# Attention's walk laid out anew in a one-core ViT layer: two places for other work in a step, value products later, norms' operands in PSUM

## The chip, the cores and the metric

One Trainium2 chip, one core. The metric is device time in microseconds (us) of one execution of the whole kernel. Matmul runs on PE (its weight loads are shown as PEld), the others are DVE (VectorE), ACT (ScalarE), POOL (GpSimd) and SP (SyncE, which only issues DMAs here).

## What is computed

A transformer layer on 16 batches of 256 tokens, width 512, with a state-space token mixer in front. Cut to what matters here:

```
h = token_mixer(...)                      # [16, 256, 512]
x = layernorm(h)                          # (h - mean) / sqrt(var + 1e-5)
q = x @ Wq                                # 16 heads of 32 plain + 64 rotary columns
c = x @ Wdkv;  k_plain, v = c @ Wukv      # latent of 128
k_rot = x @ Wkr                           # one rotary key for all heads
q_rot, k_rot = rope(q_rot), rope(k_rot)
p = softmax(causal((q_plain @ k_plain.T + q_rot @ k_rot.T) / sqrt(96)))
h = h + (p @ v) @ Wo
h = h + gelu(layernorm(h) @ W1 + b1) @ W2 + b2
```

## The kernel before

The program has three parts, one after the other: `token_mixer`, `attention`, `feed_forward`. The change touches `attention` alone. There a token tile is 128 rows, so a batch has two (`TT`). Products that need fp32 accuracy are three float32r matmuls (high by high, high by low, low by high; helper `three`, L910 to L918), which is why a projection's result is copied out twice: ACT writes the rounded high part (`xt_hi`, `ck_hi`, `o_hi`), DVE the rest (`xt_lo`, `ck_lo`, `o_lo`).

The order of the work is written out by hand. `attention_order` (L535) builds one list, `ORDER`, of stages, and every engine walks the same list (`batches()`, L655) and does its own share of each stage, so the list is each engine's queue. One pass over the list is an **iteration**: heads 2 to 15 of batch b, heads 0 and 1 of batch b+1, the projections of batch b+1 and the output part of batch b-1. There are 18 iterations, from -1 to 16; 1 to 14 are complete. A pass is cut into **steps**; step s holds these stages of head pipelines, always in this order in the kernel before: REC of head s-3, S of head s-1, EXP of head s-2, then what the table `FILL` (L509) gives for the step, then, every fourth step, PV, then PT of head s-6. I write S9 for stage S of head 9, and a trailing number for parts of other stages.

- **S**: PE computes a head's causal scores into one of two banks (L993, L994; four matmul records), DVE adds the mask, scales and takes the negated row maxima (L894, called the max below). PE's S of head n waits for the max of head n-2.
- **EXP**: ACT, two activations with row sums (L794). **REC**: DVE takes reciprocals (L899), POOL multiplies the probabilities by them (L721).
- **PT**: PE transposes the probabilities (L1002); ACT or DVE copies them to `probs_t` (L800 for heads in the tuple `PT_ACT`, else L903). PT of head n waits for the copy of head n-2.
- **PV**: value products of four heads (L1011, 16 records), which wait for the copies of all four; then `o_hi` on ACT (L804) and `o_lo` on DVE (L906).
- **LNS, LNR, LNN** (first norm) and **LN2S, LN2R, LN2N** (second): DVE's statistics (L818 to L823), ACT's first guess of 1/sqrt by a logarithm and an exponential (L741, L743), then one Newton step in five dependent operations of 128x2 on DVE (`newton_step`, L829 to L837) and the normalising itself on POOL (L702). **XT, X2T**: PE transposes the normalised tile (L955), ACT and DVE copy it.
- **QR** (rotary queries, four parts; DVE's `rotate` L849, L850; POOL's `add_rope` L708; eight DMAs by SP), **QN** (plain queries, ACT L773, eight DMAs), **KR/KRX** (rotary key; POOL writes it for all heads, L730), **CKV** (latent), **KN** (plain keys, copied by ACT L778 and DVE L882, two copies each), **V**, **WO** (output projection; DVE adds it to `h_sb`, L888). A name with a slash is the first half of the matmuls of that stage.

XT, CKV, KR, QN, QR, KN, V, WO and X2T write into two `shared` banks in turn. PE may begin such a stage only when the copies out of the stage that had the same bank before are done (`FREES`, L647).

Of the kernel before, what the change touches and what calls it, by code (L numbers as in the profile page):

```python
# [30 lines left out]
HEADS, DH, ROPE, LATENT = 16, 32, 64, 128  # L31
# [3 lines left out]
TT = SEQ // P  # L35
EPS = 1e-5
# [7 lines left out]
WO = WUV + HEADS * DH  # L44
# [44 lines left out]
def token_mixer(nc, c_parts, log_dt, log_w_real, w_imag, weights, whi, wlo, ident, mixed):  # L89
# [412 lines left out]
                    last.then_inc(half_done, 1)  # L502


PT_ACT = (0, 1, 2, 4, 8, 9, 12, 13, 14, 15)
PT_LAG = 5
EARLY = 3
STEPS = HEADS + PT_LAG + 2
FILL = {  # L509
    3: [("LOAD", 1, 0), ("WO/", -1, 0)],  # L510
    4: [("WO", -1, 0)],
    5: [("WO/", -1, 1), ("LNS", 1, 0)],
    6: [("WO", -1, 1), ("LN2S", -1, 0), ("LNR", 1, 0)],
    7: [("QR/", 0, 3), ("LNN", 1, 0), ("LN2R", -1, 0)],
    8: [("QR", 0, 3), ("LN2N", -1, 0)],
    9: [("XT", 1, 0)],
    10: [("XT", 1, 1)],
    11: [("X2T", -1, 0)],
    12: [("X2T", -1, 1)],
    13: [("QR/", 1, 0)],  # L520
    15: [("QR", 1, 0)],
    16: [("CKV", 1, 0)],
    17: [("KR", 1, 0)],
    18: [("QN/", 1, 0), ("KRX", 1, 0)],
    19: [("QN", 1, 0), ("V", 1, 0)],
    20: [("KN", 1, 0), ("QN/", 1, 1)],
    21: [("QN", 1, 1), ("V", 1, 1)],
    22: [("QR/", 1, 1)],
    STEPS: [("QR", 1, 1), ("KN", 1, 1)],
    STEPS + 1: [("QR/", 1, 2)],  # L530
    STEPS + 2: [("QR", 1, 2)],
}


def attention_order(fill):  # L535
    def head_stages(step, ahead):

        before, after = [], []
        if 1 <= step <= HEADS:
            before.append(("S", ahead, step - 1))  # L540
        if 2 <= step <= HEADS + 1:
            before.append(("EXP", ahead, step - 2))
        if 3 <= step <= HEADS + 2:
            before.insert(0, ("REC", ahead, step - 3))
        if step >= PT_LAG + 5 and (step - PT_LAG - 1) % 4 == 0:
            after.append(("PV", ahead, (step - PT_LAG - 1) // 4 - 1))
        if PT_LAG + 1 <= step <= HEADS + PT_LAG:
            after.append(("PT", ahead, step - PT_LAG - 1))
        return before, after

    order = []
    for step in range(EARLY, STEPS + EARLY):
        before, after = head_stages(step, 0) if step < STEPS else head_stages(step - STEPS, 1)
        order += before + fill.get(step, []) + after
    return order


# [4 lines left out]
def attention(nc, mixed, whi, wlo, ident, rope_tok, rope_feat, causal, h2_dram, x2_dram):  # L562

    with ExitStack() as ctx:
        def sb(name, shape, dt=F32):
            return ctx.enter_context(nc.sbuf_tensor(name, shape, dt))

        def bank(name, shape):
            return ctx.enter_context(nc.psum_tensor(name, shape, F32))

        def sem(name):
# [7 lines left out]
        h_sb = sb("h_sb", [P, 3, TT, DIM])  # L579
        xn = [sb(f"xn{j}", [P, TT, DIM]) for j in range(2)]  # L580
        stats = [sb(f"stats{j}", [P, TT, 6]) for j in range(2)]
        meanvar = [sb(f"meanvar{j}", [P, TT, 2]) for j in range(2)]
        lnt = [sb(f"lnt{j}", [P, 6, TT]) for j in range(2)]
        xt_hi = sb("xt_hi", [P, KD, SEQ], F32R)
        xt_lo = sb("xt_lo", [P, KD, SEQ], F32R)
        ck_hi = sb("ck_hi", [P, SEQ], F32R)
# [221 lines left out]
        def _(dve):  # L808
# [452 lines left out]
```

## Time and profile before

| | |
|---|---|
| runs | 1788.56, 1792.87, 1793.14 us (median 1792.87) |
| the profiled execution | 1789.97 us, span 1788.2 us |
| token mixer / attention / feed-forward, from the span's start | 0 to 183 / 183 to 1065 / 1065 to 1788 us |
| PE busy over the span | 1654.3 us (93%) |
| DVE, ACT, POOL busy | 812.5, 761.9, 661.1 us |

PE's busy time counts a matmul to its modelled end, so start-to-start distances tell more than it does of how fast PE goes on. The granted clock is given as a share of full speed (1.00 is 2.4 GHz, 0.50 is 1.2 GHz).

### The profile page before, as it was taken

How to read it: one execution, taken by the hardware profiler on the slowest of the kernel's cores; microseconds unless marked ns; L12 is line 12 of the kernel's file. 1: busy time of each engine (PE TensorE's matmuls, PEld its weight loads, DVE VectorE, ACT ScalarE, POOL GpSimd, SP SyncE). 2: the span in 40 equal slices, each digit the busy share in tenths (PEclk: the TensorE clock that was granted, in tenths of full speed). 3: DMA queues.
4: the chain of work that ended last, by engine and by line, in shares of the span. 5: the costliest groups of instructions: out<-in, count | busy, mean ns of one | idle time of the engine just before them, and what ended most of it. 6: DMA issues, size and time to landing. Idle time of an engine off the chain costs nothing. (4 is left out here: it accounts for less than half of the span.)

```text
span 1788.2 us, 32933 instructions
## 1 busy us (share of the span) xinstructions
PE 1654.3 (93%) x11552; PEld 1431.1 (80%) x11552; DVE 812.5 (45%) x2378; ACT 761.9 (43%) x2054; POOL 661.1 (37%) x895
## 2 busy tenths in 40 slices
PE   1888799999999999999999959999999999999998
PEld 1888688888988888888888847888888888888886
DVE  8995456666555766655666532211111111111111
ACT  5762255555555555455555542323232323232321
POOL 2885344545444544444544439511111111111110
PEclk9999799999999999999999979999999999999999
DMA  1342211222221222221222133210101010101000
GB/s 53 113 145 101 69 45 51 61 65 60 66 57 51 64 63 63 63 59 49 66 63 70 46 116 119 76 65 10 60 14 56 18 52 22 48 23 47 23 23 24
DMA packets 101409, 104.69 MB, mean 59 GB/s; under 512 B 17056, under 2 KB 75296, under 8 KB 101280
## 3 DMA queue, kind: packets, MB, share of 16 engines
q1 hardware_dynamic: 83712, 89.40, 16.2%
q10 hardware_dynamic: 17568, 13.63, 2.6%
q8 instruction: 73, 1.20, 0.3%
q14 instruction: 56, 0.46, 0.1%
HBM read 44.24 MB, written 33.55 MB: 44 GB/s over the span
## 5 line engine op out<-in xcount | busy, mean ns | idle before, releaser
L1150 DVE TENSOR_TENSOR g_lo<-g_raw,g_hi 128x512 fp32r<-128x512 f32 x128 | 100.3, 783 | 543.5 <-ACT g_hi L1142 543.5
L1139 ACT ACTIVATE g_raw<-up_bank,b 128x512 f32<-128x512 f32 x128 | 88.0, 687 | 498.1 <-PE up_bank L1170 498.1
L916 PE MATMUL shared<-xt_hi,whi 128*128 128x256 f32 x896 | 278.8, 311 | 1.8 <-DVE xt_lo L866 1.5
L721 POOL TENSOR_SCALAR probs<-probs,recips 128x128 f32<-128x128 f32 (+1 forms) x512 | 210.1, 424 | 186.6 <-DVE recips L899 186.5
L794 ACT ACTIVATE probs<-probs,neg_max 128x128 f32<-128x128 f32 (+1 forms) x512 | 227.4, 447 | 108.9 <-DVE neg_max L894 108.0
L918 PE MATMUL shared<-xt_hi,wlo 128*128 128x256 f32 x896 | 250.8, 280 | 0.0
L917 PE MATMUL shared<-xt_lo,whi 128*128 128x256 f32 x896 | 250.4, 280 | 0.0
L1168 PE MATMUL up_bank<-x_hi,up_hi 128*128 128x512 f32 x512 | 201.6, 394 | 12.2 <-POOL up_lo L1119 11.4
L1170 PE MATMUL up_bank<-x_hi,up_lo 128*128 128x512 f32 x512 | 202.9, 396 | 0.0
L1180 PE MATMUL out_bank<-down_hi,g_hi 128*128 128x512 f32 x512 | 202.6, 396 | 0.0
L1181 PE MATMUL out_bank<-down_lo,g_hi 128*128 128x512 f32 x512 | 202.5, 396 | 0.0
L1182 PE MATMUL out_bank<-down_hi,g_lo 128*128 128x512 f32 x512 | 202.4, 395 | 0.0
L1169 PE MATMUL up_bank<-x_lo,up_hi 128*128 128x512 f32 x512 | 201.2, 393 | 0.0
L1103 POOL TENSOR_TENSOR x_lo<-x_raw,x_hi 128x512 fp32r<-128x512 f32 x28 | 35.3, 1292 | 422.5 <-ACT x_hi L1134 422.5
L916 PEld LDWEIGHTS shared<-xt_hi,whi 128*128 128x128 f32 x896 | 169.6, 189 | 14.3 <-DVE q_sin L850 6.5
L894 DVE CUSTOM_DVE_ANT_0 probs<-s_bank,mask 128x128 f32<-128x128 f32 (+1 forms) x512 | 160.3, 351 | 38.8 <-PE s_bank L994 36.0
L917 PEld LDWEIGHTS shared<-xt_lo,whi 128*128 128x128 f32 x896 | 169.8, 190 | 2.5
L499 PE MATMUL ypsum<-vt,wts 128*64 128x128 f32 x2048 | 121.0, 283 | 53.3 <-DVE wts L457 44.9
L708 POOL TENSOR_TENSOR q_cos<-q_cos,q_sin 128x512 f32<-128x512 f32 x64 | 82.0, 1282 | 238.7 <-DVE q_sin L850 238.7
L918 PEld LDWEIGHTS shared<-xt_hi,wlo 128*128 128x128 f32 x896 | 169.1, 189 | 0.0
L499 PEld LDWEIGHTS ypsum<-vt,wts 128*64 128x64 f32 x2048 | 119.0, 143 | 55.1 <-DVE wts L457 48.6
L994 PE MATMUL s_bank<-k_t,q_t 96*128 96x256 f32 x512 | 159.9, 395 | 0.0
(164 smaller groups left out, 3150.1 us busy)
## 6 DMA issues: line engine op xcount, KB each, us to landing
q_t<-q_cos SPq DMA_DIRECT2D x512, 32.0 KB, 1.9
mixed<-ystage SPq DMA_DIRECT2D x32, 256.0 KB, 2.4
q_t<-q_nope SPq DMA_DIRECT2D x256, 32.0 KB, 1.8
h_dram<-h_sb SPq DMA_DIRECT2D x16, 512.0 KB, 2.8
x_dram<-x_t SPq DMA_DIRECT2D x16, 512.0 KB, 3.3
x_raw<-x_dram SPq DMA_DIRECT2D x32, 256.0 KB, 5.7
res<-h_dram SPq DMA_DIRECT2D x8, 1024.0 KB, 5.7
out<-res SPq DMA_DIRECT2D x32, 256.0 KB, 2.1
```

The lines of the kernel that those rows point to most:

```text
L499: last = pe.matmul(ypsum[p][rows, e, :], wts[:, b, (r * TT + t) * HE + he, :], v[:, b, t * HE + he, :], start=s == 0 and r == 0, stop=s == ...
L721: ins = pool.tensor_scalar(probs[:, n % RING, cols], probs[:, n % RING, cols], recips[:, n, t:t + 1], 1.0, ALU.mult, ALU.mult)
L794: ins = act.activation(probs[:, n % RING, cols], probs[:, n % RING, cols], ACT.Exp, bias=neg_max[:, n, t:t + 1], scale=-1.0, accum_out=sum ...
L916: pe.matmul(out, lh, rh, start=first and n == 0, stop=False)
L917: pe.matmul(out, lh, rl, start=False, stop=False)
L918: last = pe.matmul(out, ll, rh, start=False, stop=final and n == len(pairs) - 1)
L1168: pe.matmul(up_bank[m % 2][:], up_hi[:, m, k, :], x_hi[:, k, :], start=k == 0, stop=False)
L1169: pe.matmul(up_bank[m % 2][:], up_hi[:, m, k, :], x_lo[:, k, :], start=False, stop=False)
L1170: last = pe.matmul(up_bank[m % 2][:], up_lo[:, m, k, :], x_hi[:, k, :], start=False, stop=k == KD - 1)
L1180: pe.matmul(out_bank[t][:], g_hi[:, m % G, rows], down_hi[:, m, :], start=m == 0, stop=False)
L1181: pe.matmul(out_bank[t][:], g_hi[:, m % G, rows], down_lo[:, m, :], start=False, stop=False)
L1182: last = pe.matmul(out_bank[t][:], g_lo[:, m % G, rows], down_hi[:, m, :], start=False, stop=m == NM - 1)
```

## The change

- `FILL` is a new table. Each step now has two lists: work ahead of PT and work behind it. Stages move to other steps: the second norm's LN2R and LN2N from steps 7 and 8 to step 11, X2T from 11 and 12 to 13 and 14, XT from 9 and 10 to 8 and 9, step 10 has no filling, both halves of QR part 0 stand in step 12, KN part 0 and part 1 in steps 19 and 20 with one PT between them, and S1 directly behind S0.
- PV is no longer placed by a rule but by the table, and each comes a step later against the copies that it needs: PV0 behind PT5 in step 11 (it was ahead of PT4 in step 10), PV1 in step 15, PV2 in step 20, PV3 in step 22.
- `PT_ACT`: the copies of heads 5, 6 and 7 go from DVE to ACT, and those of 8, 9 and 12 from ACT to DVE. Each engine has as many as before.
- LNN stands behind PT0 and ahead of LN2S in step 6 (it was in step 7).
- `meanvar` and the Newton step's scratch lie in a PSUM bank, `norm_bank`. The five operations stay five: the first is now (var + eps) times the guess, the second times the guess again; outputs that POOL reads stay in SBUF.

```diff
-PT_ACT = (0, 1, 2, 4, 8, 9, 12, 13, 14, 15)
+PT_ACT = (0, 1, 2, 4, 5, 6, 7, 13, 14, 15)
...
+    6: ([("WO", -1, 1), ("LNR", 1, 0)], [("LNN", 1, 0), ("LN2S", -1, 0)]),
+    7: ([("QR/", 0, 3)], [("QR", 0, 3)]),
+    8: ([], [("XT", 1, 0)]),
+    9: ([], [("XT", 1, 1)]),
+    11: ([("LN2R", -1, 0), ("LN2N", -1, 0)], [("PV", 0, 0)]),
+    12: ([], [("QR/", 1, 0), ("QR", 1, 0)]),
+    13: ([], [("KR", 1, 0), ("X2T", -1, 0)]),
...
+    18: ([], [("V", 1, 0)]),
+    19: ([("KN", 1, 0)], []),
+    20: ([("KN", 1, 1), ("PV", 0, 2), ("QN/", 1, 1)], []),
...
+        if 3 <= head <= HEADS + 2:
+            order.append(("REC", ahead, head - 3))
+        if 1 <= head <= HEADS:
+            order.append(("S", ahead, head - 1))
+        if 2 <= head <= HEADS + 1:
+            order.append(("EXP", ahead, head - 2))
+        order += middle
+        if PT_LAG + 1 <= head <= HEADS + PT_LAG:
+            order.append(("PT", ahead, head - PT_LAG - 1))
+        order += after
...
+        norm_bank = bank("norm_bank", [P, 2, 3, TT])
+        meanvar = [norm_bank[:, j, 0:2, :].rearrange("q x t -> q t x") for j in range(2)]
...
-                v, g, s, y, m = (lnt[j][:, k, :] for k in (0, 2, 3, 4, 5))
+                g, y, m = (lnt[j][:, k, :] for k in range(2, 5))
+                mean, var, s = (norm_bank[:, j, k, :] for k in range(3))
                 wait(dve, guess_ready[j], b, 2, 2)
-                dve.tensor_tensor(s, g, g, ALU.mult).then_inc(newton[j], 1)
+                dve.scalar_tensor_tensor(out=s, in0=var, scalar=EPS, in1=g, op0=ALU.add, op1=ALU.mult).then_inc(newton[j], 1)
                 wait(dve, newton[j], b, 5, 1)
-                dve.tensor_tensor(s, s, v, ALU.mult).then_inc(newton[j], 1)
+                dve.tensor_tensor(s, s, g, ALU.mult).then_inc(newton[j], 1)
                 wait(dve, newton[j], b, 5, 2)
                 dve.tensor_scalar(s, s, -0.5, 1.5, ALU.mult, ALU.add).then_inc(newton[j], 1)
                 wait(dve, newton[j], b, 5, 3)
-                dve.tensor_tensor(y, g, s, ALU.mult).then_inc(newton[j], 1)
+                dve.tensor_tensor(y, s, g, ALU.mult).then_inc(newton[j], 1)
```

Three places of the order, from the built programs. First **PE in steps 9 to 11 of a complete iteration**. Before, from S9 on (`xn` is the normalised tile, XT of part 1; the `pv_bank` rows are PV0):

```order
L993 MATMUL s_bank<-k_t,q_t 128x128 [waits max_ready,q_rope_in9]
L994 MATMUL s_bank<-k_t,q_t 128x256
L955 MATMUL shared<-ident,xn 128x128 [waits xn_ready0,rope_read]
L955 MATMUL shared<-ident,xn 128x128 x3
L1011 MATMUL pv_bank<-probs_t,v_sb 32x256 [waits v_ready,o_lo_ready,pt_dve,pt_act]
L1011 MATMUL pv_bank<-probs_t,v_sb 32x256 x3
L1011 MATMUL pv_bank<-probs_t,v_sb 32x128 x4
```

Now, from S9 on:

```order
L989 MATMUL s_bank<-k_t,q_t 128x128 [waits max_ready,q_rope_in9]
L990 MATMUL s_bank<-k_t,q_t 128x256
L998 MATMUL pt_bank<-ident,probs 128x128 [waits pt_dve,pt_act,norm_ready]
L998 MATMUL pt_bank<-ident,probs 128x128 x2
L989 MATMUL s_bank<-k_t,q_t 128x128 [waits max_ready,q_rope_in10]
L990 MATMUL s_bank<-k_t,q_t 128x256
L998 MATMUL pt_bank<-ident,probs 128x128 [waits pt_dve,pt_act,norm_ready]
L998 MATMUL pt_bank<-ident,probs 128x128 x2
L1007 MATMUL pv_bank<-probs_t,v_sb 32x256 [waits v_ready,o_lo_ready,pt_dve,pt_act]
```

Between the transposes of head 3 and PV0 there stood S9 and one XT; now XT of part 1, S9, PT4, S10 and PT5 stand there.

Second, **DVE from the rotation of QR part 3 to the copy of head 3** (L903 before, L899 now). Before, the second norm's Newton step lies between S7's max (L894, ahead of L849) and S8's:

```order
L849 TENSOR_TENSOR q_cos<-shared,cos_q 128x512
L850 TENSOR_TENSOR q_sin<-shared,sin_q 128x512
L829 TENSOR_TENSOR lnt<-lnt 128x2
L831 TENSOR_TENSOR lnt<-lnt 128x2
L833 TENSOR_SCALAR lnt<-lnt 128x2
L835 TENSOR_TENSOR lnt<-lnt 128x2
L837 SCALAR_TENSOR_TENSOR lnt<-meanvar,lnt 128x2
L899 RECIPROCAL recips<-sums 128x2
```

Now, the same stretch, from the rotation on; the Newton step of the second norm is gone from it (it follows S10's max in step 11), and the first norm's is done ahead of the rotation:

```order
L845 TENSOR_TENSOR q_cos<-shared,cos_q 128x512
L846 TENSOR_TENSOR q_sin<-shared,sin_q 128x512
L895 RECIPROCAL recips<-sums 128x2
L890 ISA probs,neg_max<-s_bank,mask 128x128
L890 ISA neg_max 128x1
L890 ISA probs,neg_max<-s_bank,mask 128x256
L890 ISA neg_max 128x1
L862 TENSOR_TENSOR xt_lo<-shared,xt_hi 128x4x128
L895 RECIPROCAL recips<-sums 128x2
```

Behind the rotation DVE now goes straight to S7's max, the first `xt_lo` part and S8's max; the copy of head 3 follows.

Third, **ACT in steps 16 to 20**, where V part 0 and both parts of KN now come close together. Now:

```order
L789 ACTIVATE probs,sums<-probs,neg_max 128x256
L779 ACTIVATE v_sb<-shared 128x512 [waits done_V]
L773 ACTIVATE k_t<-shared 32x2x256 [waits done_S,done_KN]
L773 ACTIVATE k_t<-shared 32x2x256
L795 ACTIVATE probs_t<-pt_bank 128x384 [waits done_PV,done_PT]
L773 ACTIVATE k_t<-shared 32x2x256 [waits done_S,done_KN]
L773 ACTIVATE k_t<-shared 32x2x256
L799 ACTIVATE o_hi<-pv_bank 128x256 [waits done_PV]
```

Before, from the same V copy on:

```order
L784 ACTIVATE v_sb<-shared 128x512 [waits done_V]
L800 ACTIVATE probs_t<-pt_bank 128x384 [waits done_PV,done_PT]
L778 ACTIVATE k_t<-shared 32x2x256 [waits done_S,done_KN]
L778 ACTIVATE k_t<-shared 32x2x256
L800 ACTIVATE probs_t<-pt_bank 128x384 [waits done_PV,done_PT]
L773 ACTIVATE q_nope<-shared 128x512 [waits q_nope_in1,done_QN]
```

Between the two pairs of key copies there is now one copy of a PT; before, the second pair came behind QN part 1, V part 1, two copies of PTs and one `o_hi`.

## Rows read from the trace of the kernel before

**Rows 1.** Windows of core 0: us, busy us (count) of PE, PEld, DVE, ACT, POOL, PEclk, DMA share, GB/s.

```profile
183.00:1065.00 882.00, 818.65 (x6432) 733.26 (x6432) 534.36 (x2061) 463.66 (x1522) 408.77 (x673) 0.97 0.21 60
```

**Rows 2.** Timeline, PE: first output projection of iterations 1 and 15; start us, us, operation.

```profile
262.86 0.59 PE L916 MATMUL shared<-whi,o_hi 128*128 128x512 f32 x1
...
1009.41 0.59 PE L916 MATMUL shared<-whi,o_hi 128*128 128x512 f32 x1
```

**Rows 3.** Waits of PE over the span: us in total, times, longest us.

```profile
PE pv_bank L1011 <- issue: 39.1, 18, 2.8
```

**Rows 4.** Timeline, PE in iteration 5, from XT0 to PV0 and the stage behind.

```profile
490.06 0.60 PE L955 MATMUL shared<-ident,xn 128*128 128x128 f32 x4
490.50 0.49 PE L1002 MATMUL pt_bank<-ident,probs 128*128 128x128 f32 x3
490.83 0.39 PE L993 MATMUL s_bank<-k_t,q_t 96*128 96x128 f32 x2
...
491.48 0.60 PE L955 MATMUL shared<-ident,xn 128*128 128x128 f32 x4
494.52 0.86 PE L1011 MATMUL pv_bank<-probs_t,v_sb 128*32 128x256 f32 x16 [2.44 <-issue]
495.31 0.55 PE L1002 MATMUL pt_bank<-ident,probs 128*128 128x128 f32 x3
```

**Rows 5.** Timeline, DVE in the same stretch.

```profile
485.32 1.29 DVE L818 BATCH_NORM_STATS2 stats<-h_sb 128x6 f32<-128x512 f32 x2
...
489.28 0.69 DVE L849 TENSOR_TENSOR q_cos<-shared,cos_q 128x512 f32<-128x512 f32 x1
...
490.48 0.17 DVE L829 TENSOR_TENSOR lnt<-lnt 128x2 f32<-128x2 f32 x1
...
491.13 1.22 DVE L833 TENSOR_SCALAR lnt<-lnt 128x2 f32<-128x2 f32 x1
...
493.27 0.69 DVE L866 TENSOR_TENSOR xt_lo<-shared,xt_hi 128x512 fp32r<-128x512 f32 x1
493.88 0.55 DVE L903 COPY probs_t<-pt_bank 128x384 f32<-128x384 f32 x1
494.34 0.16 DVE L899 RECIPROCAL recips<-sums 128x2 f32<-128x2 f32 x1
...
494.95 0.69 DVE L866 TENSOR_TENSOR xt_lo<-shared,xt_hi 128x512 fp32r<-128x512 f32 x1
```

**Rows 6.** Timeline, POOL in the same stretch.

```profile
491.06 1.27 POOL L708 TENSOR_TENSOR q_cos<-q_cos,q_sin 128x512 f32<-128x512 f32 x1
```

**Rows 7.** One line (duration ns min/median/max); then groups of DVE, 300:950 (busy us, mean ns, idle before).

```profile
L833 DVE TENSOR_SCALAR lnt<-lnt x32: 169/170/1224, 183.9 to 1051.9; 128x2 f32<-128x2 f32 x32
...
L882 DVE COPY k_t<-shared 32x512 f32<-32x512 f32 x50 | 34.6, 692 | 36.3 <-PE shared L918 35.6
```

**Rows 8.** Windows of 3.3 us: the first, one and the last of nine at half clock.

```profile
280.80:284.10 3.30, 3.30 (x24) 2.26 (x24) 1.49 (x7) 1.64 (x6) 2.14 (x6) 0.50 0.20 50
495.90:499.20 3.30, 3.30 (x14) 2.99 (x14) 1.63 (x8) 2.54 (x9) 0.88 (x3) 0.51 0.16 40
922.50:925.80 3.30, 3.30 (x15) 3.01 (x14) 1.61 (x7) 2.47 (x9) 0.95 (x3) 0.50 0.16 40
```

**Rows 9.** Timeline, PE: S0 and S1 of the next batch and what follows each.

```profile
525.71 0.39 PE L993 MATMUL s_bank<-k_t,q_t 96*128 96x128 f32 x2
...
526.54 0.38 PE L916 MATMUL shared<-xt_hi,whi 128*128 128x256 f32 x1
...
528.06 0.39 PE L993 MATMUL s_bank<-k_t,q_t 96*128 96x128 f32 x2
...
528.53 0.47 PE L916 MATMUL shared<-xt_hi,whi 128*128 128x256 f32 x1
```

**Rows 10.** Timeline, ACT: an EXP of head 7 and the copy behind it.

```profile
489.99 0.39 ACT L794 ACTIVATE probs<-probs,neg_max 128x128 f32<-128x128 f32 x1
...
490.87 0.58 ACT L762 ACTIVATE xt_hi<-shared 128x512 fp32r<-128x512 f32 x1
```

More of the change, by code:

```diff
@@ L509 @@
 FILL = {
[L510 to L531, printed above, removed]
+    3: ([("WO/", -1, 0)], [("LOAD", 1, 0)]),
+    4: ([("WO", -1, 0)], []),
+    5: ([("LNS", 1, 0)], [("WO/", -1, 1)]),
+    6: ([("WO", -1, 1), ("LNR", 1, 0)], [("LNN", 1, 0), ("LN2S", -1, 0)]),
+    7: ([("QR/", 0, 3)], [("QR", 0, 3)]),
+    8: ([], [("XT", 1, 0)]),
@@ new lines @@
+    9: ([], [("XT", 1, 1)]),
+    11: ([("LN2R", -1, 0), ("LN2N", -1, 0)], [("PV", 0, 0)]),
+    12: ([], [("QR/", 1, 0), ("QR", 1, 0)]),
+    13: ([], [("KR", 1, 0), ("X2T", -1, 0)]),
+    14: ([], [("X2T", -1, 1)]),
+    15: ([], [("CKV", 1, 0), ("PV", 0, 1), ("QN/", 1, 0)]),
+    16: ([], [("QN", 1, 0)]),
+    18: ([], [("V", 1, 0)]),
+    19: ([("KN", 1, 0)], []),
+    20: ([("KN", 1, 1), ("PV", 0, 2), ("QN/", 1, 1)], []),
+    21: ([("QN", 1, 1)], []),
+    22: ([("KRX", 1, 0), ("V", 1, 1), ("QR/", 1, 1)], [("PV", 0, 3)]),
@@ L532 @@
+    STEPS: ([], [("QR", 1, 1)]),
+    STEPS + 2: ([("QR/", 1, 2), ("QR", 1, 2)], []),
 }
 def attention_order(fill):
[L536 to L549, printed above, removed]
@@ L551, in attention_order @@
     order = []
     for step in range(EARLY, STEPS + EARLY):
-        before, after = head_stages(step, 0) if step < STEPS else head_stages(step - STEPS, 1)
-        order += before + fill.get(step, []) + after
+        head, ahead = (step, 0) if step < STEPS else (step - STEPS, 1)
+        middle, after = fill.get(step, ([], []))
+        if 3 <= head <= HEADS + 2:
+            order.append(("REC", ahead, head - 3))
+        if 1 <= head <= HEADS:
+            order.append(("S", ahead, head - 1))
@@ L581, in attention @@
         stats = [sb(f"stats{j}", [P, TT, 6]) for j in range(2)]
-        meanvar = [sb(f"meanvar{j}", [P, TT, 2]) for j in range(2)]
-        lnt = [sb(f"lnt{j}", [P, 6, TT]) for j in range(2)]
+        lnt = [sb(f"lnt{j}", [P, 5, TT]) for j in range(2)]
         xt_hi = sb("xt_hi", [P, KD, SEQ], F32R)
@@ L701, in normalise @@
                 for t in range(TT):
-                    pool.tensor_scalar(xn[j][:, t, :], h_sb[:, b % 3, t, :], lnt[j][:, 4, t:t + 1],
-                                       lnt[j][:, 5, t:t + 1], ALU.mult, ALU.add).then_inc(xn_ready[j], 1)
+                    pool.tensor_scalar(xn[j][:, t, :], h_sb[:, b % 3, t, :], lnt[j][:, 3, t:t + 1],
+                                       lnt[j][:, 4, t:t + 1], ALU.mult, ALU.add).then_inc(xn_ready[j], 1)
             def add_rope(b, n):
@@ L834, in newton_step @@
                 wait(dve, newton[j], b, 5, 3)
-                dve.tensor_tensor(y, g, s, ALU.mult).then_inc(newton[j], 1)
+                dve.tensor_tensor(y, s, g, ALU.mult).then_inc(newton[j], 1)
                 wait(dve, newton[j], b, 5, 4)
-                dve.scalar_tensor_tensor(out=m, in0=meanvar[j][:, :, 0], scalar=-1.0, in1=y,
+                dve.scalar_tensor_tensor(out=m, in0=mean, scalar=-1.0, in1=y,
                                          op0=ALU.mult, op1=ALU.mult).then_inc(newton[j], 1)
```

## The prediction

> **What bounds the kernel now.** I read first how the span divides, then PE's start-to-start distances in attention, and only then the engines that PE waits for. Attention is 882 us of the span, and PE is the busiest engine in it with 818.65 us [rows 1]. A complete iteration takes (1009.41 - 262.86)/14 = 53.3 us [rows 2]. PE's waits name one place: 39.1 us ahead of `pv_bank` products, 18 times, the longest 2.8 us [rows 3]. The timeline of PE shows it in one iteration. XT0 starts at 490.06 and the next stage 0.44 us later, PT takes 0.33 us, S 0.65 us. After XT1 at 491.48 the products of PV0 start only at 494.52: 3.04 us where 0.44 is the work, so **2.60 us are lost** [rows 4]. (The 2.44 us that the trace calls idle count from the modelled end.)
>
> Who was late? PV0 needs the copy of PT3, which DVE does. It started at 493.88 and took 0.55 us, to 494.43; PV0 starts 0.09 us later [rows 5]. PT3 itself was issued at 490.50. So DVE was 3 us behind. Going back along its queue: two rows of statistics at 485.32 (1.29 us), the rotation 489.28 to 490.48, then the second norm's Newton step, where one operation on 128x2 took 1.22 us, from 491.13 to 492.35. Only behind it came S8's max, then an `xt_lo` part at 493.27 and the copy [rows 5]. At 491.06 POOL had begun the addition of the rotary parts, 1.27 us, to 492.33 [rows 6]. The small operation ended when POOL's did. That is a wait on POOL, not work: over its 32 executions the same operation has a minimum of 169, a median of 170 and a maximum of 1224 ns [rows 7].
>
> The stall has a second price. The granted clock is 0.50 (1.2 GHz) for at least 3.3 us from 495.9 on, 1.4 us behind the start of PV0 in this iteration; there are nine such stretches in the complete iterations, the first at 280.8, the last at 922.5 [rows 8]. In each, PE does half the work: 1.65 us lost. Each lies right behind the long wait. In front of these stretches PE had stood for 2.6 us. A third loss: S0 of the next batch starts at 525.71, and the QR half behind it at 526.54, 0.83 us; behind S1 the same takes 528.53 - 528.06 = 0.47 us. 0.36 us go to the `shared` bank, which waits for the rotation of QR1, only one KN earlier [rows 9].
>
> **The change, part by part.**
>
> *PV0's stall.* Let 0 be the start of S7 on PE in step 8, which is the issue end of the second half of QR3. With the durations above PE would run S7 0.65, PT2 0.33, XT0 0.44, S8, PT3, XT1, then S9 and PT4, and reach S10 at 3.8, PV0 at 4.8 and S11 at 5.6. DVE in the new order has by then: rotation from 0.2, 1.20 us; S7's max 0.61; `xt_lo` 0.61; S8's max 0.61; copy of PT3 0.46; `xt_lo` 0.61; S9's max 0.61. (Rotation: 489.28 to 490.48; `xt_lo`: 493.27 to 493.88; copy: to 494.34; reciprocal and max together: 494.34 to 494.95 [rows 5].) S8's max, which S10 needs, ends at 3.2: 0.6 us early. The copy of PT3 ends at 3.7, a full 1.1 us ahead of PV0. S9's max ends at 4.9, 0.7 us ahead of S11. Handing over from engine to engine (0.1 to 0.2 us each) takes some of that. Is DVE free at 0? In step 6 it has the statistics (1.29 us and, as an estimate, 0.4 for the three small operations behind them) and now also the Newton step ahead of them; but step 7 has no Newton step and holds both halves of QR3, 1.52 us of PE each [rows 9]. From the end of WO1 to 0 PE needs 0.33 + 0.65 + 1.52 + 0.33 + 1.52 = 4.3 us; DVE needs the addition to `h_sb` (0.6 like `xt_lo`, an estimate), Newton (five times 0.2, an estimate from the 0.17 of rows 7 and a gap), statistics 1.7, S6's max 0.61: 3.9. It is just free. So the stall goes: 2.60 x 14 = **36.4 us**. The other four waits of the row are 39.1 - 14 x 2.44 = 4.9 us in the first and last iterations, where there is less work to put in between; I take half, **2.4 us**, with 0 and 4.9 as ends.
>
> *ACT, which gets PT5 to PT7.* An EXP with its two reads takes 0.88 us (489.99 to 490.87), an `xt_hi` copy at most 0.58 [rows 10]; for a PT copy, the guess and `o_hi` I take 0.45 each as an estimate between these rows. Steps 8 to 11 give ACT four EXPs, two `xt_hi`, three PT copies, the guess and `o_hi`: 3.5 + 1.1 + 5 x 0.45 = 6.9 us against PE's 5.6 until S11. It falls 1.3 us behind, but what PE needs of it then is the copy of PT4, for PT6 at 6.2. By the same count that is through at about 5 (three EXPs, two `xt_hi` and two copies), and step 12 then has two QR halves (3.0 us) to catch up in. I price it 0.
>
> *The half-clock stretches.* If what sets them off is PE's long wait, all nine go: 9 x 1.65 = **14.9 us**. Five of the fourteen long waits set off none, so there is no simple threshold in them, and the other end is 0. I take all, since each stretch follows that wait and none lies elsewhere in the complete iterations.
>
> *S1 behind S0.* The bank of QR part 2 was then last used by V1, long copied: 0.36 x 15 = **5.4 us** (ends 0 and 5.4).
>
> *Norms' operands in PSUM.* The five operations no longer take two SBUF inputs or SBUF in and out in the third one. The row shows that operation ending with POOL's [rows 5, 6]. The Trainium skill ("SBUF — State Buffer", the rules on the shared port pair) says that a VectorE operation in a two-port mode, or with two SBUF inputs, and a GpSimd operation exclude each other for the whole instruction; the trace agrees (1.22 us against 0.17). Against the change speaks the skill's "VectorE: DVE Perf Modes", the section on the errata of SBUF sources: 120 instead of 58 fixed cycles for a PSUM source, by which, as an estimate, five operations of about 65 ns more each would cost 0.3 us per norm. By the rows, the third operation costs between 0.17 and 1.22 us. In the new order a Newton step has 0.4 us to spare in step 6 and far more in step 11, so the sum takes 0.
>
> *V0, KN0, KN1 in steps 18 to 20.* Here KN1 needs V0's copy, and QN part 1 needs both of KN0's. From the end of QN0 PE has two PTs, V, KN, PT, KN, PV2: 3 x 0.33 + 3 x 0.76 (half of 1.52, six matmuls being half of a QR half's twelve [rows 9]) + 0.79 [rows 4] = 4.1 us until the matmuls of QN part 1. ACT copies QN0 and does EXP of head 15 (0.15 + 0.58 + 0.88 = 1.6 [rows 10]); DVE waits for that, then copies PT12 (0.46) and KN0, 2 x 0.69 [rows 7]: 3.5. ACT copies V (0.58) and its part of KN0, at DVE's price 1.38: 3.6. It fits, with 0.5 us.
>
> *Not moved:* the DMAs of QN and QR are issued behind the same copies, SP's queue keeps LN2S ahead of QR3, and POOL's broadcast of the rotary key (KRX) still stands between the additions of QR0 and QR1, so its queue is the same there.
>
> *Sum:* 36.4 + 2.4 + 14.9 + 5.4 = 59.1 us. Three places have margins of only 0.4 to 0.6 us, before the handing over; I allow 0.25 us per complete iteration for them, 3.5 us. Against the profiled execution: 1790.0 - 59.1 + 3.5 = 1734.4, say **1734 us**, 3.1% down. The median of the runs is 2.9 us over that execution, the lowest 1.4 under it.
>
> **The rivals.**
>
> *Partly given back* (chance 0.17). ACT or DVE becomes the bound in steps 8 to 11 or 18 to 20, with waits of 1 to 1.5 us per iteration, and some half-clock stretches stay. For it: the margins above. Against: ACT and DVE are busy only 464 and 534 of 882 us [rows 1]. 1734 + 14 x 1.25 + 4 x 1.65 = 1758 us.
>
> *The wait only moves* (0.03). PV0 behind PT5 meets an equally late copy. Against: DVE lost 1.2 us of its 3 to POOL alone, and the copy of PT3 stands two heads earlier than PV0. Only S1's 5.4 us are won: 1785 to 1790 us.
>
> *Slower by key copies* (0.03). The place is KN1, PV2 and QN part 1. If DVE and ACT come there late, nothing covers KN's copies: 2 x 2 x 0.69 = 2.8 us and V's 0.6, with two PT copies of 0.5 behind each other, 4.4 us per iteration; being longer than the wait at PV0, it keeps the nine slow stretches. 1734 + 14 x 4.4 + 14.9 = 1810 us. It begins at a lateness of 0.5 us, but makes the kernel slower only from 4 us per iteration, as that is what is won. Against it: behind step 17 neither engine has another head's work until S0, so a lateness of that size has no source in the rows.
>
> **How the numbers follow.** Forecast 0.77, the rivals 0.17, 0.03, 0.03. The range takes the forecast's own ends: lower, all 4.9 us of the outer waits and no allowance, and 5 us for details such as stage changes on PE, 1723; upper, the first rival, 1760. Differences under 0.3% (5 us) are about what a measurement of this kernel can tell from no change. Faster 0.94, same 0.03, slower 0.03.
>
> **What would show it.** PE's wait ahead of `pv_bank` in complete iterations gone, or under 0.3 us; no granted clock of 0.50 in the complete iterations; an iteration of 49.2 to 49.6 us; L829, the third Newton operation, near 0.2 us whatever POOL does; QR part 2 0.47 us behind S1's start. Wrong would be: a wait of PE over 0.5 us ahead of S10, S11 or the matmuls of QN part 1, or slow stretches that stay although no wait over 1 us does.

## The result, and the profile after

| | before | after |
|---|---|---|
| median | 1793.01 us (1788.56 to 1793.65, 4 runs) | 1739.51 us (1738.17 to 1740.93, 4 runs) |
| the profiled execution | 1789.97, span 1788.2 | 1740.93, span 1739.1 |

The ratio is 0.9707, 95% interval [0.9689, 0.9725]: 53.5 us or 2.9% faster, where the forecast of 1734 was a ratio of 1734.4/1789.97 = 0.9690.

The profile after, in the order of the rows of before. First the window that holds exactly the fourteen complete iterations (columns as in [rows 1]), between these two starts of the first output projection of iterations 1 and 15 (timeline, PE):

```profile
261.54:960.31 698.77, 698.77 (x5631) 633.13 (x5629) 442.33 (x1807) 401.32 (x1330) 357.25 (x588) 1.00 0.22 64
```

```profile
261.54 0.59 PE L912 MATMUL shared<-whi,o_hi 128*128 128x512 f32 x1
...
960.31 0.59 PE L912 MATMUL shared<-whi,o_hi 128*128 128x512 f32 x1
```

An iteration takes 698.77/14 = 49.91 us (53.3 in [rows 2]). PE is busy for all of it, and the granted clock is 1.00: there is neither a wait nor a stretch at half clock left in the complete iterations. So 746.55 - 698.77 = 47.8 of the 49.1 us between the two spans lie here.

PE's waits over the whole span (us, times, longest):

```profile
PE ypsum L499 <- DVE wts L457: 46.0, 4, 39.6
PE shared L951 <- POOL xn L697: 16.3, 3, 11.0
PE up_bank L1164 <- POOL up_lo L1115: 12.8, 2, 11.5
PE ypsum L499 <- ACT ystage L292: 8.0, 3, 3.4
PE ypsum L499 <- POOL vt L241: 2.6, 2, 1.3
PE s_bank L989 <- DMA q_t<-q_cos: 1.7, 1, 1.7
```

The line of [rows 3], 39.1 us ahead of `pv_bank`, is gone. What is left belongs to the token mixer, the feed-forward part and the first iterations.

PE in iteration 5, from XT0 to PV0 and PT6 (compare [rows 4]):

```profile
474.01 0.60 PE L951 MATMUL shared<-ident,xn 128*128 128x128 f32 x4
...
475.44 0.60 PE L951 MATMUL shared<-ident,xn 128*128 128x128 f32 x4
...
476.86 0.39 PE L989 MATMUL s_bank<-k_t,q_t 96*128 96x128 f32 x2
...
477.52 0.49 PE L998 MATMUL pt_bank<-ident,probs 128*128 128x128 f32 x3
477.94 0.86 PE L1007 MATMUL pv_bank<-probs_t,v_sb 128*32 128x256 f32 x16
478.73 0.49 PE L989 MATMUL s_bank<-k_t,q_t 96*128 96x128 f32 x2
...
479.49 0.49 PE L998 MATMUL pt_bank<-ident,probs 128*128 128x128 f32 x3
```

PV0 follows PT5 after 0.42 us. DVE in the same stretch (compare [rows 5]):

```profile
473.23 0.69 DVE L845 TENSOR_TENSOR q_cos<-shared,cos_q 128x512 f32<-128x512 f32 x1 [0.32 <-PE shared L914]
...
476.50 0.55 DVE L899 COPY probs_t<-pt_bank 128x384 f32<-128x384 f32 x1
476.97 0.68 DVE L862 TENSOR_TENSOR xt_lo<-shared,xt_hi 128x512 fp32r<-128x512 f32 x1
...
480.05 0.17 DVE L829 TENSOR_SCALAR norm_bank<-norm_bank 128x2 f32<-128x2 f32 x1
```

DVE was so little behind that it waited 0.32 us for the matmuls ahead of the rotation. The copy of PT3 gave way to the next operation at 476.97, 0.97 us ahead of PV0 (the prediction had counted 1.1). S8's max, which S10 needs, was through when that copy started at 476.50, only 0.36 us ahead of S10's first matmul (counted: 0.6). The second norm's third Newton operation now stands at 480.05, behind PV0. Over all 32 executions (duration ns min/median/max; compare [rows 7]):

```profile
L829 DVE TENSOR_SCALAR norm_bank<-norm_bank x32: 168/168/168, 185.3 to 1000.3; 128x2 f32<-128x2 f32 x32
```

That is the predicted 0.2 us, but it does not yet test the PSUM operands: in this walk POOL is at work during only 2 of the 32 executions. e2 and e3 test them.

And S1 with the QR half behind it, timeline of PE (compare [rows 9]):

```profile
507.01 0.39 PE L989 MATMUL s_bank<-k_t,q_t 96*128 96x128 f32 x2
...
507.48 0.47 PE L912 MATMUL shared<-xt_hi,whi 128*128 128x256 f32 x1
```

That is the 0.47 us of the prediction. An iteration of 49.91 us, however, lies outside its 49.2 to 49.6, although PE waits nowhere. Something in PE's own work had become slower. The same stages showed it: the first matmul of a QR half is followed by the others some 0.120 us apart, where 0.118 stood before in most projections, and an output projection takes 1.58 instead of 1.565 us. The experiments began there.

### The profile page after: what moved, and what is told of

It reads as the page before. It is cut to its first block and busy times, and to the rows that moved or that the text cites. A ratio compares the mean times of both kernels' runs of the same rounds, so it can differ in the third digit from the quotient of the medians.

```text
span 1739.1 us, 32949 instructions
## 1 busy us (share of the span) xinstructions
PE 1640.9 (94%) x11552; PEld 1422.1 (82%) x11552; DVE 781.9 (45%) x2378; ACT 758.7 (44%) x2054; POOL 662.1 (38%) x895
## 5 line engine op out<-in xcount | busy, mean ns | idle before, releaser
L912 PE MATMUL shared<-xt_hi,whi 128*128 128x256 f32 x896 | 272.2, 304 | 2.4 <-DVE xt_lo L862 1.5
L499 PEld LDWEIGHTS ypsum<-vt,wts 128*64 128x64 f32 x2048 | 117.0, 142 | 58.5 <-DVE wts L457 49.7
L990 PE MATMUL s_bank<-k_t,q_t 96*128 96x256 f32 x512 | 152.9, 380 | 0.0
```

The costliest lines, as they stand in the source:

```text
L499: last = pe.matmul(ypsum[p][rows, e, :], wts[:, b, (r * TT + t) * HE + he, :], v[:, b, t * HE + he, :], start=s == 0 and r == 0, stop=s == ...
L912: pe.matmul(out, lh, rh, start=first and n == 0, stop=False)
```

## The experiments

Ratios are to the kernel before on the same chip, with their 95% intervals; an iteration is the distance from the first output projection of iteration 1 to that of iteration 15, over 14.

| run | median us | ratio | iteration us |
|---|---|---|---|
| after | 1739.51 | 0.9707 [0.9689, 0.9725] | 49.91 |
| e1_pad48 | 1734.74 | 0.9676 [0.9657, 0.9695] | 49.50 |
| e2_order_only | 1734.63 | 0.9674 [0.9656, 0.9692] | 49.53 |
| e3_psum_only | 1763.78 | 0.9834 [0.9816, 0.9852] | 51.32 |
| e4_pv_later | 1761.97 | 0.9824 [0.9806, 0.9843] | 51.14 |
| e5_pad80 | 1740.71 | 0.9723 [0.9701, 0.9745] | 49.95 |
| e6_delay | 1800.48 | 1.0054 [1.0036, 1.0072] | 53.61 |
| e7_s1_apart | 1733.13 | 0.9684 [0.9658, 0.9709] | 49.43 |
| e8_ptact_old | 1739.81 | 0.9712 [0.9689, 0.9735] | 49.81 |
| e9_pad112 | 1738.54 | 0.9703 [0.9676, 0.9729] | 49.86 |
| e10_pad_behind_xt | 1739.1 | 0.9707 [0.9681, 0.9734] | 49.87 |
| e11_pad176 | 1733.62 | 0.9679 [0.9657, 0.9701] | 49.53 |
| e12_pad304 | 1733.81 | 0.9678 [0.9656, 0.9699] | 49.51 |

### e1: the addresses of before

The norms' tensors in SBUF have become smaller: `meanvar` is gone (2 x 16 bytes per partition) and `lnt` lost a row (2 x 8). Everything allocated behind them, `xt_hi` first, moved down by 48 bytes. An unused tensor takes their place.

```diff
         lnt = [sb(f"lnt{j}", [P, 5, TT]) for j in range(2)]
+        pad = sb("pad", [P, 12])
         xt_hi = sb("xt_hi", [P, KD, SEQ], F32R)
```

> The changed kernel with 48 bytes of unused SBUF ahead of xt_hi, so that xt_hi and all later tensors of attention have the addresses they had before the change (it had shortened the norms' tensors by 48 bytes). In the changed kernel the 128x256 matmuls of the projections stand 0.120 us apart, before the change 0.118, which is 0.35 us of an iteration's 49.9. Theory (addresses): the distance goes back to 0.118, an iteration takes 49.5 us, and the whole 5 to 7 us less than the changed kernel, about 1733. Rival (PE's own rate once nothing makes it wait): no change, 0.120 and 1739.5.

1734.74 us, and an iteration of 49.50. The window of its complete iterations:

```profile
259.13:952.08 692.95, 692.95 (x5630) 627.67 (x5629) 442.38 (x1807) 401.19 (x1330) 358.86 (x588) 1.00 0.23 65
```

Same work, same clock, PE busy throughout in both, and 698.77 - 692.95 = 5.8 us less. The intervals of the two ratios overlap a little, but the iteration leaves no doubt: nearly all iterations of one kernel are equal within 0.01 us (I call these undisturbed), 49.89 after and 49.48 here. Where it lies is best seen at QR part 0, whose two halves stand directly behind each other, from their first matmul to S12. After, from 479.74 to 482.69, 2.95 us:

```profile
479.74 0.36 PE L912 MATMUL shared<-xt_hi,whi 128*128 128x256 f32 x1
...
482.69 0.39 PE L989 MATMUL s_bank<-k_t,q_t 96*128 96x128 f32 x2
```

With the pad, 2.81 us; and one WO stage, 459.21 to 460.77, 1.56 us (in the kernel after, 463.17 to 464.76, 1.59):

```profile
459.21 0.58 PE L913 MATMUL shared<-whi,o_hi 128*128 128x512 f32 x1
...
460.77 0.39 PE L990 MATMUL s_bank<-k_t,q_t 96*128 96x128 f32 x2
...
475.69 0.36 PE L913 MATMUL shared<-xt_hi,whi 128*128 128x256 f32 x1
...
478.50 0.39 PE L990 MATMUL s_bank<-k_t,q_t 96*128 96x128 f32 x2
```

The place of SBUF operands sets the pace of the matmuls that read them. No instruction differs otherwise.

### e2: the new walk alone

The walk and `PT_ACT` of after, with the norms' code and tensors of before (so its addresses too).

```diff
-        lnt = [sb(f"lnt{j}", [P, 5, TT]) for j in range(2)]
+        meanvar = [sb(f"meanvar{j}", [P, TT, 2]) for j in range(2)]
+        lnt = [sb(f"lnt{j}", [P, 6, TT]) for j in range(2)]
...
-        norm_bank = bank("norm_bank", [P, 2, 3, TT])
-        meanvar = [norm_bank[:, j, 0:2, :].rearrange("q x t -> q t x") for j in range(2)]
```

> The new walk, PV places and PT_ACT, but the norms' operands in SBUF as before. Theory: the order alone removes PV0's wait and the half-clock stretches, as copy of PT3 has 1.1 us to spare there; a Newton operation of up to 1.2 us in step 6 or 11 is covered. 1733 to 1741, with the distance of 0.118 if addresses set it. Rival: the Newton step of the first norm, now in step 6 ahead of the statistics, waits for POOL by 1 us, and PE waits at S10 by 0.5 us per iteration: 1747 or more.

1734.63, the same as e1, and every stretch of PE's work in an undisturbed iteration agrees with e1 within 0.001 us: **in the new walk the PSUM operands bring nothing**. The reason shows in the third Newton operation with operands in SBUF (ns min/median/max):

```profile
L827 DVE TENSOR_SCALAR lnt<-lnt x32: 168/169/172, 183.9 to 994.6; 128x2 f32<-128x2 f32 x32
```

POOL is not at work on anything during any of these 32 executions; before, it was in the middle of an addition of rotary parts in 13. Where the operation stands now, it needs no protection.

### e3: PSUM operands alone

The kernel before with the norm code of the change (and, without a pad, the moved addresses).

```diff
+        norm_bank = bank("norm_bank", [P, 2, 3, TT])
+        meanvar = [norm_bank[:, j, 0:2, :].rearrange("q x t -> q t x") for j in range(2)]
...
-                dve.tensor_tensor(s, g, g, ALU.mult).then_inc(newton[j], 1)
+                dve.scalar_tensor_tensor(out=s, in0=var, scalar=EPS, in1=g, op0=ALU.add, op1=ALU.mult).then_inc(newton[j], 1)
```

> The old walk with the norms' operands in PSUM. Theory: DVE is 1.05 us (third operation) plus 0.25 us (second) less late at the copy of PT3, so PV0's wait falls from 2.60 to 1.3 us: 14 x 1.3 = 18 us won, 1775. If the half-clock stretches need the long wait they go as well: 15 us more, 1760. Addresses may cost 5 of it. Rival: POOL's additions only shift the wait to another operation of DVE, and it stays 1790.

1763.78 us: 29.8 us by its ratio, though half of the wait stays. Iteration 5, timelines of PE, of DVE and of POOL:

```profile
481.81 0.60 PE L957 MATMUL shared<-ident,xn 128*128 128x128 f32 x4
...
483.54 0.86 PE L1013 MATMUL pv_bank<-probs_t,v_sb 128*32 128x256 f32 x16 [1.13 <-issue]
```

```profile
481.20 0.17 DVE L835 TENSOR_SCALAR norm_bank<-norm_bank 128x2 f32<-128x2 f32 x1
```

```profile
481.20 1.27 POOL L709 TENSOR_TENSOR q_cos<-q_cos,q_sin 128x512 f32<-128x512 f32 x1
```

The operation and POOL's addition start together, and DVE's takes 0.17 us. In [rows 5, 6] it took 1.22 and ended with POOL's. It is no single case: POOL is at work during 30 of the 32 executions (28 times on a multiplication of probabilities, twice on such an addition), and all took the same (ns min/median/max):

```profile
L835 DVE TENSOR_SCALAR norm_bank<-norm_bank x32: 168/168/168, 183.7 to 1021.7; 128x2 f32<-128x2 f32 x32
```

By the rule on the shared port pair in the Trainium skill, "SBUF — State Buffer", a VectorE operation without that port need not wait, and this row agrees. PV0 starts 1.73 us behind XT1 instead of 3.04, so the wait is 1.29 us instead of 2.60. And no complete iteration has a stretch at half clock:

```profile
261.56:980.09 718.53, 702.07 (x5631) 632.07 (x5629) 449.83 (x1807) 402.24 (x1330) 358.07 (x588) 1.00 0.22 63
```

The sum nearly closes: 14 x 1.31 for the wait + 14.9 for the clock - 5.8 for the addresses = 27.4 of the 28.0 us that the complete iterations lost (746.55 - 718.53).

### e4: value products later, alone

```diff
-        if step >= PT_LAG + 5 and (step - PT_LAG - 1) % 4 == 0:
-            after.append(("PV", ahead, (step - PT_LAG - 1) // 4 - 1))
...
+        if step in (11, 15, 19, 22):
+            after.append(("PV", ahead, (step - PT_LAG - 1) // 4 - 1 if step == 22 else (step - PT_LAG - 2) // 4 - 1))
```

> The kernel before with only PV0, PV1 and PV2 one step later, behind PT5, PT9 and PT13. Theory (DVE's lateness is what counts, not PV's place): PE then meets the same late DVE at S10 (max of S8) and PT5 (copy of PT3), so of the 2.60 us some 1.6 stay, spread over two places: 1775 to 1783, less if the half-clock stretches go, 1763. Rival (PV's place is the cause): the wait goes as a whole, 1740.

1761.97. The wait at PV0 has gone and a shorter one stands at S10, which needs the max of S8, late by the same DVE queue (waits of PE, then the timeline of iteration 5):

```profile
PE s_bank L993 <- DVE neg_max L894: 17.5, 15, 1.7
```

```profile
483.80 0.49 PE L1002 MATMUL pt_bank<-ident,probs 128*128 128x128 f32 x3
485.39 0.46 PE L993 MATMUL s_bank<-k_t,q_t 96*128 96x128 f32 x2 [1.11 <-DVE neg_max L894]
```

S10 comes 1.59 us behind PT4, where 0.33 is the work: 1.26 us lost instead of 2.60. Here too no half clock is left (1.00 from 264.00 to 979.97). Moving PV without clearing DVE's queue leaves half of the wait, at another place.

### e5: 80 bytes

The pad of e1 with 20 elements instead of 12.

```diff
-        pad = sb("pad", [P, 12])
+        pad = sb("pad", [P, 20])
```

> As the 48-byte pad, but 80 bytes. By the allocator's figures xt_hi then lies at 32 modulo 64 bytes; with 48 bytes of padding, and before the change, at 0, and in the changed kernel at 16. Theory (any start off a 64-byte line costs): like the changed kernel, 49.9 us an iteration, 1739. Rival (only starts off a 32-byte line cost): like the 48-byte pad, 49.5 us, 1734.

1740.71, iteration 49.95, as slow as without a pad. So it is not the mere presence of a pad, and an address 32 bytes on from the good one is slow again.

### e6: the wait put back

e1 with five dependent copies of 128x448 on DVE ahead of the copy of PT3 (they write a scratch tensor that nobody reads).

```diff
+                if stage == "PT" and n == 3:
+                    for r in range(5):
+                        wait(dve, scr_done, b, 5, r)
+                        dve.tensor_copy(scr[:], norm_bank[:, 0, 0, 0:1].to_broadcast([P, 448])).then_inc(scr_done, 1)
```

> The changed kernel with the 48-byte pad, and five chained copies of 128x448 on DVE (3.2 us of work that computes nothing) ahead of the copy of head 3, so that PE must wait at PT5 by about 3.2 less the 1.1 us to spare, 2.1 to 2.6 us per iteration. Theory (the half-clock stretches follow a wait of that length): some come back, and each costs 1.65 us beyond the wait; 1734 + 16 x 2.4 + 1.65 x (5 to 14) = 1780 to 1796. Rival (they had another cause in the old walk): none comes back, 1734 + 38 = 1772.

1800.48 us. PE now waits at PT5 in every iteration, 3.28 us behind S10's second product where 0.44 is the work, so 2.84 us are lost, and the half clock is back behind it (timeline of PE, then a window of 3.3 us):

```profile
710.04 0.60 PE L997 MATMUL s_bank<-k_t,q_t 96*128 96x256 f32 x2
713.32 0.52 PE L1005 MATMUL pt_bank<-ident,probs 128*128 128x128 f32 x3 [2.68 <-DVE probs_t L906]
```

```profile
714.00:717.30 3.30, 3.30 (x24) 2.37 (x17) 2.40 (x19) 2.80 (x12) 2.03 (x5) 0.50 0.07 16
```

Ten of the fourteen complete iterations have such a stretch, and they take 54.0 us or more; the other four take 52.4. That is 1.6 us for a stretch, apart from the wait. The median lies above the expected 1780 to 1796: the wait is longer than the 2.1 to 2.6 us that were counted, and an iteration without a stretch takes 52.43 us against e1's 49.48. It settles what sets the stretches off: a loss of 2.6 us on PE did in 9 of 14 iterations before and one of 2.8 us in 10 of 14 here, while some 1.3 us did in none of 28 (e3, e4). What decides between the iterations with equal waits stays open.

### e7: S1 and QR part 2 apart again

e1 with the first half of QR part 2 between S0 and S1, as before.

```diff
-    STEPS + 2: ([("QR/", 1, 2), ("QR", 1, 2)], []),
+    STEPS + 1: ([], [("QR/", 1, 2)]),
+    STEPS + 2: ([("QR", 1, 2)], []),
```

> The changed kernel with the 48-byte pad, and QR part 2's first half between S0 and S1 again, as before the change; its shared bank stays the one that V1 used. The prediction put 5.4 us on the place of S1. Theory: it is the bank alone, and this kernel runs as the 48-byte pad does, 1734. Rival (S1's place gains it): 0.36 us per iteration come back, 1740.

1733.13, iteration 49.43, if anything 0.05 us shorter than e1's undisturbed 49.48. Timeline of PE:

```profile
502.57 0.39 PE L991 MATMUL s_bank<-k_t,q_t 96*128 96x128 f32 x2
...
503.04 0.47 PE L914 MATMUL shared<-xt_hi,whi 128*128 128x256 f32 x1
```

The half stands directly behind S0 and yet starts 0.47 us behind it, not 0.83 as in [rows 9]. The 0.36 us did not hang on S1's place. They hung on the order of the `shared` banks: KN part 1 no longer stands between QR part 1 and QR part 2, so the half takes the bank that V part 1 used, whose copy is long done. The timeline of DVE bears this out. The second half of QR1's rotation, in the kernel before and here:

```profile
525.81 0.68 DVE L850 TENSOR_TENSOR q_sin<-shared,sin_q 128x512 f32<-128x512 f32 x1
```

```profile
503.38 0.68 DVE L848 TENSOR_TENSOR q_sin<-shared,sin_q 128x512 f32<-128x512 f32 x1
```

Before, it ended at 526.49 and the half of QR part 2 started 0.05 us later. Here the half starts 0.34 us before that operation begins. No run moved KN part 1 alone; the bank is read from the order and from these rows.

### e8: PT_ACT of before

e1 with the old split of the PT copies.

```diff
-PT_ACT = (0, 1, 2, 4, 5, 6, 7, 13, 14, 15)
+PT_ACT = (0, 1, 2, 4, 8, 9, 12, 13, 14, 15)
```

> The changed kernel with the 48-byte pad and the old split of the PT copies (5, 6, 7 on DVE; 8, 9, 12 on ACT). Theory (the new walk leaves both engines room there): within 2 us of 1734. Rival (DVE has the second norm, o_lo and the max in steps 11 and 12, so PT5's copy on it makes PE wait at PT7 or S12): 0.5 us per iteration, 1742.

1739.81 against e1's 1734.74: some 5 us. In a complete iteration 0.28 us are lost at one place, KN part 1, whose first matmul waits for the copy of V. Here it starts 0.51 us behind PT13; with the new `PT_ACT` (e1) 492.24 - 492.00 = 0.24. The row of e8:

```profile
495.91 0.49 PE L999 MATMUL pt_bank<-ident,probs 128*128 128x128 f32 x3
496.42 0.38 PE L913 MATMUL shared<-ck_hi,whi 128*128 128x256 f32 x1
```

14 x 0.28 = 3.9 us; iterations 0 and 15 lost another 1.8 and 0.9 us. Every other stage of an undisturbed iteration keeps its distance within 0.02 us. ACT in e8 shows the reason:

```profile
495.41 0.48 ACT L796 ACTIVATE probs_t<-pt_bank 128x384 f32<-128x384 f32 x1
495.78 0.59 ACT L780 ACTIVATE v_sb<-shared 128x512 f32<-128x512 f32 x1
```

The copy of PT12 stands ahead of V's, which ends at 496.37; KN part 1 starts 0.05 us later. The new split takes that copy from ACT, which has V and both KNs to copy there. Neither expectation was right: more than 2 us are lost, and not at PT7 or S12. What the exchange of heads 5 to 9 does by itself was not run; no distance in steps 8 to 12 changed.

### e9 and e10: which operands

e9 puts 112 bytes ahead of `xt_hi` (48 + 64). e10 puts the 48 bytes behind `xt_lo`, so that `xt_hi` and `xt_lo` stand as in the kernel after and everything behind them as before. The edit of e10 against e1:

```diff
-        pad = sb("pad", [P, 12])
         xt_hi = sb("xt_hi", [P, KD, SEQ], F32R)
         xt_lo = sb("xt_lo", [P, KD, SEQ], F32R)
+        pad = sb("pad", [P, 12])
```

> The changed kernel with 112 bytes of padding ahead of xt_hi, which puts xt_hi at 0 modulo 64 bytes again, as the 48-byte pad does, but at the other half of a 128-byte line. Theory (64-byte lines alone): as the 48-byte pad, 49.5 us an iteration, 1734. Rival (a longer line counts): the 128x256 matmuls come nearer together than 0.118 us on average, 49.1 us or less and 1729, or farther apart, 49.9 and 1740.

> The changed kernel with the 48-byte pad behind xt_lo: xt_hi and xt_lo (moving operands of the 128x256 projections) stay at 16 modulo 64, ck and o (among them the stationary operands of WO and V) and all behind them are at 0. Theory (each matmul pays for its own operands): WO's six matmuls go back from 1.58 to 1.57 us, the projections stay at 0.120 us apart; 49.8 us an iteration, 1738. Rival (another tensor's place, such as q_t's or probs', sets the rate): 49.5 us and 1734.

e9: 1738.54, iteration 49.86. A shift of 64 bytes from the good place is slow again, so the theory of 64-byte lines was wrong and its rival right. e10: 1739.1, iteration 49.87, but its slow and its quick stages are parted (timeline of PE):

```profile
461.20 0.58 PE L913 MATMUL shared<-whi,o_hi 128*128 128x512 f32 x1
...
462.76 0.38 PE L990 MATMUL s_bank<-k_t,q_t 96*128 96x128 f32 x2
...
477.72 0.36 PE L913 MATMUL shared<-xt_hi,whi 128*128 128x256 f32 x1
...
480.68 0.38 PE L990 MATMUL s_bank<-k_t,q_t 96*128 96x128 f32 x2
```

WO, which reads `o_hi` and `o_lo` from behind the pad, takes 1.56 us as in e1; QR part 0, which reads `xt_hi` and `xt_lo`, takes 2.96 us as without a pad. Each stage pays for the place of its own operands. Only the float32r products change. S, PT, PV and XT, whose operands are plain fp32, keep their distances within 0.004 us in e1, e2, e5, e9 to e12 and the kernel after, though the place of `q_t`, `k_t`, `probs`, `probs_t` and `v_sb` moves too. Whether the type is the reason was not run.

### e11 and e12: after what distance it repeats

e1's pad with 44 and with 76 elements: 176 = 48 + 128 bytes, 304 = 48 + 256.

> The changed kernel with an unused tensor of 176 bytes per partition ahead of xt_hi: 48 + 128. Theory A, what counts is the place of the operands within a stretch of 128 bytes: all of them stand as in the run with 48 bytes, so a complete iteration takes 49.48 us and the kernel 1733 to 1736 us. Theory B, the stretch is longer (256 bytes or more): an iteration of 49.8 to 49.95 us and 1738 to 1742 us, as with 0, 80 and 112 bytes. Theory C, what counts is not the place within a stretch but how far operands lie from those tensors that stand ahead of the pad: again neither 49.48, and then the run with 304 bytes is not at 49.48 either.

> The changed kernel with an unused tensor of 304 bytes per partition ahead of xt_hi: 48 + 256. Theory A (128 bytes) and theory B with a stretch of 256 bytes both give the 48-byte run's iteration of 49.48 us and 1733 to 1736 us. Theory C (distance to the tensors ahead of the pad) or a longer stretch: 49.8 to 49.95 us and 1738 to 1742 us.

e11: 1733.62 us, its undisturbed iteration 49.53. e12: 1733.81, and 49.48 exactly like e1. The medians alone would say that 128 bytes is the distance, as one theory had it. The stages say otherwise. In e11 some are slower than in e1 (QR part 0 takes 478.04 - 475.13 = 2.91 us, one WO 1.59) and some quicker (QN part 1's second half 1.465 instead of 1.500), and they nearly cancel. In e12 every one of the 59 stretches of work that PE does between one kind of stage and the next agrees with e1 within 0.002 us, QR part 0 among them:

```profile
475.74 0.36 PE L913 MATMUL shared<-xt_hi,whi 128*128 128x256 f32 x1
...
478.55 0.38 PE L990 MATMUL s_bank<-k_t,q_t 96*128 96x128 f32 x2
```

So the pattern repeats after 256 bytes (one such distance was run) and not after 128, and neither expectation for e11 was right: not equal to e1 in its stages, and not slow as a whole. Which place within the 256 bytes suits which operand was not found.

## Why the prediction was right, and where not

**PV0's stall, 36.4 us.** Right. DVE was the late one. With the second norm's Newton step behind PV0 and the first norm's ahead of the rotation, the copy of PT3 is through 0.97 us ahead. The wait is gone, and nothing of it came back at S10, S11 or QN part 1. Of the margins counted there, the rows show 0.97 us where 1.1 had been worked out, and 0.36 where 0.6 had.

**Nine half-clock stretches, 14.9 us.** Right in size (1.6 us each in e6, 1.65 predicted) and in what sets them off, which the rows before could only suggest. In the kernel before itself, the nine iterations with a stretch take 53.8 to 54.3 us and the five without 52.2 to 52.4, typically 53.9 and 52.19: 1.7 us apart.

**S1 behind S0, 5.4 us.** The 0.36 us went, and the bank was the right mechanism, but the term names the wrong move: e7 undoes S1's and keeps the gain. By the order of the banks and the rows of e7 it comes from KN part 1's new place. The prediction had the bank in its text and credited the stage that stands beside it.

**The allowance, -3.5 us.** It was meant for waits at three places with small margins, 0.25 us per iteration. None came: PE is busy for all of the complete iterations in the kernel after and in e1. Yet an iteration without a half-clock stretch went from 52.19 us to 49.48 in e1, 2.71 us, where the two terms promise 2.60 + 0.36 = 2.96. The missing 0.25 us lie in PE's own work in the new order of stages and were not taken apart. That the allowance has just this size is luck.

**ACT's split, 0.** Right for what it priced, the heavier load of ACT in steps 8 to 11: PE waits nowhere there. It missed what the split is for. Within the new walk it is worth some 5 us (e8), in steps 18 to 20, where the prediction made its sum with the new split and found 0.5 us to spare. With the old split the same stretch does not fit, by 0.28 us. As the change holds both, the forecast was not harmed.

**PSUM operands, 0.** Right for the sum, and more clearly than it was argued. In the new walk they do nothing (e2), and in the old walk alone they are worth 29.8 us even with slower matmuls (e3). The Trainium skill's "VectorE: DVE Perf Modes", in its errata, gives a PSUM source 120 fixed cycles and an SBUF source 58, by which each operation would, as an estimate, take some 65 ns more. These rows don't show it: 168 ns for L829 in PSUM, 169 for the same operation in SBUF in e2.

**The step that was missing.** The prediction had no term for what a smaller tensor does to the addresses of all behind it. It measured 5.8 us in the complete iterations (e1), and it covers the distance between forecast and result. Complete iterations of e1 against before gave 746.55 - 692.95 = 53.6 us; the prediction's terms for them (36.4 + 14.9 + 0.36 x 14 - 3.5) give 52.8, with the luck of the allowance in it (56.3 without). With the old addresses the kernel takes 1734.74 us, with its ratio of 0.9676 beside the forecast's 0.9690.

**The outer iterations, 2.4 us.** In the kernel after, iteration 0 became 4.1 us and iteration 15 2.6 us shorter, and iteration -1 1.4 us longer: 5.3 us together, where 2.4 and one 0.36 had been counted. That term was too small. In the profiled execution the token mixer and the feed-forward part, which are unchanged, took some 4 us of it back with waits (PE's waits ahead of `ypsum` and `up_bank` are 69.4 us now, the four rows above; in the profile before they were 65.6, and in that of e1 66.2, though these parts are the same in all three).

**The parts do not add.** PSUM operands alone give 29.8 us by their ratio, PV later alone 31.6, the new walk with `PT_ACT` 58.5 without the PSUM operands. Both single edits cut the wait to 1.3 us, and either cut earns the whole 14.9 us of the clock. Of that the second can earn nothing again. The walk itself was taken apart only at PV's place, S1 and `PT_ACT`; what the Newton steps' new places alone are worth was not run.

## What to carry to other kernels

Find the late engine and go back along its queue. Relieving the queue at one point (e3) and moving the waiting stage alone (e4) each left half of PE's wait; the new walk, which moves work out of the way in that queue and PV as well, left none (e2). Compare PE's start-to-start distances per stage before and after an edit, even where no matmul was touched: a tensor that shrinks by some bytes moves every operand behind it, and a pad of 48 bytes was worth 5 us here. A wait that a half-clock stretch follows costs twice; here the first 1.3 of its 2.6 us brought back the whole clock, the second half nothing of it.

The fastest kernels of the study are e7 (1733.13) and e11 (1733.62), e12 (1733.81), e2 (1734.63) and e1 (1734.74): all the new walk with operands in a good place. Their intervals overlap. All are faster than the kernel before, and by their iterations (49.43 to 49.53 us against 49.91) than the kernel after, although the intervals of their ratios overlap a little with that of the kernel after.

## What the runs showed of the hardware

- The pace of float32r matmuls depends on where in SBUF their operands start. QR part 0 (24 matmuls of 128x256) took 2.81 us at 48 and 304 bytes of padding, 2.91 at 176, 2.93 at 112, 2.95 at none; an iteration 49.48 to 49.94 us. 304 bytes, 256 more than 48, gave the pattern of 48 again. Each stage follows its own operands (e10), and stages whose operands are plain fp32 kept their distances within 0.004 us.
- A DVE operation on 128x2 with its operands in PSUM ran in 0.17 us beside a POOL operation of the kind that held the same one in SBUF for 1.22 us, and in 0.17 us in all 30 executions during which POOL was at work (e3).
- PE losses of 2.6 and 2.8 us were followed by a granted clock of 0.50 for at least 3.3 us in 19 of 28 iterations; losses of some 1.3 us in none of 28.
